# The selection's chain of sums on 32 partitions instead of 128

**Profiler page.** One profiled execution on the slowest core, in us unless ns is written; L12 is line 12 of the kernel. 1 busy time (PEld: TensorE's weight loads), 2 busy tenths in 40 slices (PEclk: granted clock), 3 DMA queues, 4 the chain that ended last, 5 costly groups with the idle time before them and its releaser, 6 DMA issues.

```text
span 1738.9 us, 25478 instructions
## 1 busy us (share of the span) xinstructions
PE 1572.0 (90%) x8462; PEld 1046.6 (60%) x8462; DVE 1097.9 (63%) x4708; ACT 518.1 (30%) x1140; POOL 208.2 (12%) x335
## 2 busy tenths in 40 slices
PE   7998997889999899789999889878999988899998
PEld 3555654567766556457767556545667755685564
DVE  4665768666557864775665776677666675545543
ACT  2336112234442212223353221323353232223220
POOL 2010001020210101020120110201300020202000
PEclk9999998889999999889999889968999998999999
DMA  8000111055311112034521101200234330662100
GB/s 326 2 25 19 38 52 49 1 180 176 131 68 37 50 38 80 25 111 159 174 79 49 55 28 63 65 1 1 97 110 159 123 100 19 209 216 72 37 31 12
DMA packets 41889, 142.03 MB, mean 82 GB/s; under 512 B 4768, under 2 KB 20128, under 8 KB 39328
## 3 DMA queue, kind: packets, MB, share of 16 engines
q1 hardware_dynamic: 38688, 132.01, 22.4%
q0 software_dynamic: 3072, 8.39, 1.4%
HBM read 124.26 MB, written 16.12 MB: 81 GB/s over the span
## 4 chain that ended last, share of the span: by engine, by line
PE 58%; DVE 13%; ACT 3%; issue 3%; DMA 2%; POOL 2%; SPq 0%; DVEq 0%; POOLq 0%; ACTq 0%
PE ps L552 38%; PE ps L706 2%; PE ps L729 2%; PE ps L640 2%; PE ps L655 2%; DVE small L1753 2%; PE ps L844 1%; PE ps L567 1%; PE ps L689 1%; DVE two L1862 1%; PE ps L916 1%; ACT one L1538 1%; PE ps L1033 1%; POOL slots_in L1443 1%; DMA ring<-in_experts 1%
## 5 line engine op out<-in xcount | busy, mean ns | idle before, releaser
L552 PE MATMUL ps<-xnT,ring 128*128 128x512 f32 x576 | 275.9, 630 | 12.5 <-DVE xnT L1747 5.2
L552 PEld LDWEIGHTS ps<-xnT,ring 128*128 128x128 f32 x576 | 113.5, 203 | 144.6 <-issue 135.0
L1538 ACT ACTIVATE one<-ps,small 128x288 f32<-128x288 f32 (+2 forms) x256 | 104.9, 459 | 232.9 <-DVE small L1921 232.9
L552 PE MATMUL ps<-ring,two 128*128 128x256 f32 x516 | 129.6, 393 | 1.1 <-issue 0.9
L552 PE MATMUL ps<-two,ring 128*128 128x128 f32 (+1 forms) x768 | 117.6, 308 | 7.0 <-DVE two L2253 4.2
L1921 DVE CUSTOM_DVE_ANT_0 ps<-ps,constb 128x288 f32<-128x288 f32 (+2 forms) x256 | 99.5, 430 | 38.5 <-PE ps L640 25.4
L1946 DVE COPY one<-ps 128x512 f32<-128x512 f32 (+1 forms) x144 | 85.8, 596 | 44.1 <-PE ps L655 37.4
L552 PEld LDWEIGHTS ps<-two,ring 128*128 128x128 f32 x768 | 97.4, 199 | 21.8 <-issue 20.7
L1342 POOL TENSOR_SCALAR small<-small 128x4 f32<-128x4 f32 x44 | 13.2, 299 | 809.1 <-DVE small L1756 809.1
L552 PEld LDWEIGHTS ps<-ring,two 128*128 128x128 f32 x516 | 97.7, 198 | 20.5 <-issue 8.3
L844 PEld LDWEIGHTS ps<-small,onesk 128*128 128x128 f32 x384 | 65.0, 191 | 73.9 <-DVE small L2002 49.5
(11 more groups left out here) (340 smaller groups left out, 2906.3 us busy)
## 6 DMA issues: line engine op xcount, KB each, us to landing
ring<-in_experts SPq DMA_DIRECT2D x60, 768.0 KB, 4.4
ring<-in_first SPq DMA_DIRECT2D x16, 1024.0 KB, 4.8
ring<-in_second SPq DMA_DIRECT2D x16, 768.0 KB, 4.5
ring<-in_first SPq DMA_DIRECT2D x12, 768.0 KB, 4.3
ring<-in_wint SPq DMA_DIRECT2D x12, 768.0 KB, 4.2
two<-slots_in SPq DMA_DIRECT2D x9, 640.0 KB, 6.0
slots_out<-two SPq DMA_DIRECT2D x45, 128.0 KB, 4.4
ring<-in_second SPq DMA_DIRECT2D x8, 512.0 KB, 3.6
```

The lines of the kernel that those rows point to most:

```text
L552: ins = T.matmul(out_, lhs(k), rhs(k), start=start and k == ks[0], stop=stop and k == ks[-1])
L1538: taken(A(probs[:, slot_of(u), j, 0:WIN[qt]], psb((b, "S", u, j))[:, 0:WIN[qt]], ACT.Exp, bias=nm[:, u % 2, j:j + 1], scale=-1.0), (b, "S" ...
```

**Timings so far.**

| what | before |
|---|---|
| time, median of 3 runs | 1738.19 us (1733.1 to 1753.56) |
| the profiled execution: its time, its span | 1740.69 us, 1738.9 us |
| granted TensorE clock, mean | 0.936 |
| PE busy, PEld busy | 1572.0 us (90%), 1046.6 us |
| DVE busy, ACT busy, POOL busy | 1097.9 us (63%), 518.1 us, 208.2 us |
| chain that ended last, by engine | PE 58%, DVE 13%, ACT 3% |
| the chain's products (L844) in it | 1.4% |

**Reference program.**

```python
def coor_descent(s, k, n_iters, eps):
    logk = jnp.log(jnp.asarray(k, dtype=s.dtype))
    def step(ab, _):
        a, b = ab
        sb = (s + b) / eps
        a = eps * (logk - jax.scipy.special.logsumexp(sb, axis=-1, keepdims=True))
        b = -jax.nn.relu(s + a)
        return ((a, b), None)
    a0 = jnp.zeros_like(s[..., :1])
    b0 = -s
    (a, b), _ = jax.lax.scan(step, (a0, b0), None, length=n_iters)
    return jnp.exp((s + a + b) / eps)
...
light_out = feed_forward(x, light_gamma, light_w1, light_b1, light_w2, light_b2)
s = jnp.einsum('bnd,d->bn', x, routing_token)
effective_k = min(NUM_HEAVY * FETCH_K_RATIO, n)
scores = coor_descent(s, effective_k, N_ITERS, EPS)
sel_scores, sel_idx = jax.lax.top_k(scores, NUM_HEAVY)
```

**Change tried.** The scores of a batch are also spread so that each of 32 partitions holds 16 of them: one multiplication of the score row by an identity mask, one reduction. The steps work on these, and the product that sums over the partitions takes a 32x32 part of the constant matrix (in every twelfth step 32 rows and 128 columns, as all partitions need its logarithm). The scalars' room grows, and both order strings are new (the same pieces, woven in another order).

```diff
-WEAVE = ("sfsfssffsfffsffffsssssfffsffffsfsfssfsfsfsffsfsfsfsfsssfsfsfssffsfffffssfsfsfsfsfsffsfsfsffsfsfsfffs"
...
+WEAVE = ("ffffsffsfffsfssfsffffsfffsfsffsfsfsfsfsfsffsfsfsffsfsffsfsffsfsffffsffssffsfsfssffsfsffffsffssffffffff"
...
-        SMALL = 1490
+        SMALL = 1542
...
-        ce = sm(NT)
-        ev = sm(NT)
-        jc = sm(NT)
+        s32 = sm(S // 32)
+        ce = sm(S // 32)
+        ev = sm(S // 32)
+        jc = sm(S // 32)
...
-                        ins = T.matmul(chain[:, n:n + 1], onesk[:, :], rs[:, n % 2:n % 2 + 1], start=True, stop=True)
+                        wide = P if n % ITERS == ITERS - 1 else 32
+                        ins = T.matmul(chain[0:wide, n:n + 1], onesk[0:32, 0:wide], rs[0:32, n % 2:n % 2 + 1],
+                                       start=True, stop=True)
...
-                        A(ev, ce, ACT.Exp).then_inc(ev_ready, 1)
+                        A(ev[0:32, :], ce[0:32, :], ACT.Exp).then_inc(ev_ready, 1)
...
                 V.reduce_max(nmax, krow, AX_X, negate=True).then_inc(lse_max, 1)
+
+                spread = hH[0:32, 6, :].rearrange("p (c j) -> p c j", c=32)
+                link(V.tensor_tensor(spread, srow[0:32, :].rearrange("p (c j) -> p c j", c=32),
+                                     K("ident")[0:32, 0:32].unsqueeze(2).broadcast_to([32, 32, S // 32]), ALU.mult))
+                link(V.reduce_sum(s32[0:32, :], spread.rearrange("p c j -> p j c"), AX_X))
                 yield "xt1"
...
-                    V.tensor_scalar(ce, scol, lsh[:, r % 2:r % 2 + 1], 60.0, ALU.subtract, ALU.min).then_inc(ce_ready, 1)
+                    V.tensor_scalar(ce[0:32, :], s32[0:32, :], lsh[0:32, r % 2:r % 2 + 1], 60.0, ALU.subtract,
+                                    ALU.min).then_inc(ce_ready, 1)
...
-                        level = psb(chain)[:, n - 1:n]
-                    V.tensor_scalar(jc, ev, level, 0.0, ALU.min, ALU.add,
-                                    accum_out=rs[:, n % 2:n % 2 + 1]).then_inc(rowsum_ready, 1)
+                        level = psb(chain)[0:32, n - 1:n]
+                    V.tensor_scalar(jc[0:32, :], ev[0:32, :], level, 0.0, ALU.min, ALU.add,
+                                    accum_out=rs[0:32, n % 2:n % 2 + 1]).then_inc(rowsum_ready, 1)
```

More of the change, by code:

```diff
@@ L141 @@
 SECOND += [f"m{m}" for m in range(6)] + ["y70", "y71"]
-WEAVE = ("sfsfssffsfffsffffsssssfffsffffsfsfssfsfsfsffsfsfsfsfsssfsfsfssffsfffffssfsfsfsfsfsffsfsfsffsfsfsfffs"
[L143 to L149, removed]
+WEAVE = ("ffffsffsfffsfssfsffffsfffsfsffsfsfsfsfsffsfsfsffsfsffsfsffsfsffffsffssffsfsfssffsfsffffsffssffffffff"
+         "sffsfsffsfsffsffffsfffsffffsffsfsffsfffffffffsfsfssfsfffsfsfsssfsffsfsffsffssfsffsfsfsfsfsfsffsfsfsf"
+         "sfsfsfsffsfsffsffssfsffsffsffsfssssssfss")
+END = ("fffffsffsffsfssfsffffsfffsfsffsfffsfsffsfsfffsfsffsfffsfsffffsffsfffsfsffsffssfffsfffsffffffsfffffss"
+       "fffffffffffffssffffsfsfffffffffffsffsffffffffffffsffsffsffffffffffsfsfsfsfsfsfffsfsffffffffffffsssff"
+       "sfssffsssfffssfssffffffsssfsffffsffffffffsfsfssfsffffsffsffsffsffsffsffsfffsfsffffssfffffsfsfsfsfsff"
+       "ffsffsfsfsfffsffsffsffffffffffffff")
 assert WEAVE.count("f") == len(FIRST) and WEAVE.count("s") == len(SECOND)
```

**Estimate beforehand.** The prediction took TensorE, busy for 90% of the span, to bound the kernel. Its sum was 1738 - 19 (smaller loads) + 2 (VectorE's sums) + 3 (added passes) = 1724 us, with a range of 1702 to 1746.

**Outcome.** Change in run time: +1.9%.

| what | before | after |
|---|---|---|
| time, median | 1744.06 us (1733.1 to 1753.56, 4 runs) | 1777.34 us (1775.04 to 1781.37, 4 runs) |
| ratio, 95% interval | | 1.0186 (1.0147 to 1.0225) |
| span of the profiled execution | 1738.9 us | 1779.5 us |
| granted TensorE clock, mean | 0.936 | 0.916 |
| PE busy, PE idle | 1572.0 us, 166.9 us | 1617.1 us, 162.4 us |

What follows compares the result with a forecast made beforehand.

Steps and rivals of the forecast that it cites:

- the start of the sum: The time of the whole kernel before the change, from which the forecast counted savings and costs: 1738 us.
- The new order counted as nothing: Weaving the two batches' work in another order: taken as no gain or loss, with several microseconds of spread.
- A smaller weight load saves 0.10 us in each of 192 steps: In the chain's products, loads of 32 instead of 128 columns: 0.10 us saved a step with overlap, 19 us in all.
- the tight step that the prediction had read: A chain step in a tight stretch, from one weight load at 166.97 to the next at 167.68: read as 0.70 us.
- The load for other work began 0.22 us after the chain's: In a tight stretch of the chain: from this gap, a chain product was said to hold TensorE for about 0.22 us.
- VectorE's sums over 16 instead of 4 elements: VectorE's sum in each chain step: 0.01 us more a step where it is on the path, 2 us in all.
- two added passes: VectorE's two passes over 512 elements in each batch: 4 x 1.4 = 5.5 us, half taken as exposed, 3 us.
- The strongest way to the other side: Around the chain: little saved, new order opens TensorE waits and lowers its clock, some 1755 us; slower by over 1%: 0.16.

**Why the prediction was wrong.**

The prediction was 1724 us, slightly faster; measured were 1777 us, 1.9% slower than the kernel before. The main cause is the new order of the two batches' work, which had been counted as nothing. The kernel before with nothing but the new order strings took 1764.4 us against 1746.8 us (ratio 1.0122), and the change with the old strings put back took only 1757.5 us (1.0045). The second cause is the small product, from which the gain was expected and which turned out a loss. Part of the distance is the start of the sum: it took 1738 us, the median of three executions, for the kernel before, which later had a mean of 1746.7 us over 26.

Below, "at equal clock" means the difference that is left after each execution's time at half clock (1.2 instead of 2.4 GHz) is allowed for, at 0.34 us for each microsecond of it; that price is the common slope over 66 executions of eight kernels.

- **The new order counted as nothing, with several microseconds of spread.** This step failed, and it is the largest: 17.6 us between the means of the kernel before and the same with the new order (1746.7 and 1764.3). The order takes the dense products of the expert tiles, which belong to the second half of the batch before, out of attention. In attention TensorE works in short bursts between VectorE's and ScalarE's parts; after 21 us in which it was busy for 17 us, the granted clock fell to half and stayed there for nearly all of the 35 us that followed. The attention of the second batch had 31 us at half clock before and 68 us with nothing but the new order. Over the whole span the executions had 37 us more at half clock, as other stretches had less. Executions of one and the same kernel, whose times follow their clock, put a price on that: 0.34 us for each microsecond at half clock, so an estimated 12.6 us. The other 4.9 us of the order are there at equal clock; no run here takes them apart.
- **A smaller weight load saves 0.10 us in each of 192 steps, 19 us in all.** This step had the wrong sign. Where TensorE had nothing under way when the chain's load came, a step fell from 0.73 to 0.56 us, more than expected. But where other products still ran, the tight step that the prediction had read, beside two products of 256 columns, went from 0.71 to 0.78 us (0.70 in the prediction is a slip of reading). It was also a rare kind: with the orders of before in both, the 75 steps beside two such products had a median of 0.79 us with the old chain and 0.78 with the new one, and the 50 beside two of 512 columns 1.08 and 1.20 us. In the kernel before, the chain's weight load starts while the other products still run; with the 32x32 part it starts only as they end. With the 128x128 product put back, and the rest of the new chain kept, the tight steps were 0.71 and 1.08 us again and the kernel 7.5 us faster at equal clock. With products of 32 rows and 128 columns they were 0.94 and 1.36 us and the kernel 25.5 us slower than with 32x32. The Trainium skill says in "TensorEngine Tiling (Array Packing)", Key Properties, that changing the tiling mode drains TensorE; these runs agree, with these sizes.
- **The load for other work began 0.22 us after the chain's, so that is what the chain's product holds TensorE for.** The reading of the row was right and what was made of it was not: a load of 32 columns elsewhere (122 ns) stood between loads of the same form, so it says what the load takes, not what it costs among loads of 128x128. With the 32x32 product the next load followed after 0.15 us, and this saving was given back ahead of the chain's load.
- **VectorE's sums over 16 instead of 4 elements, 2 us; two added passes, 3 us exposed of 5.5.** The sign was right and the size too high. The sums took the same 219 ns, so that term was nothing; the two passes took 0.67 and 1.01 us, 6.7 us over four batches. Together with ScalarE's part on 32 partitions they cost 2.0 us (1.0 to 3.0) at equal clock, not 5.
- **The strongest way to the other side: the load isn't what limits a step, the new order opens waits and lowers the clock, 1755 us.** The first part held: where other products ran, the smaller load saved nothing. The lower clock came. New waits did not: TensorE's idle time fell from 166.9 to 162.4 us in the profiled executions while its busy time rose from 1572.0 to 1617.1. The price was set too low, since the case held little saving and no loss in the chain.

The terms, between the means: 17.6 us of order and 8.3 us of the new chain make 25.9 us of the 31.1 us. The new chain's 8.3 us are 7.5 us of the product's form and 2.0 us of VectorE's part at equal clock, less about 1.3 us for 4 us less at half clock. The remaining 5.2 us appear only with both together, and they go with the clock: the changed kernel had 52 us more at half clock, the two halves of the change by themselves 37 more and 4 less, while at equal clock the halves (4.9 and 9.5 us) already make more than the whole (13.5 us). Why the clock falls further with both stays open.

That it is the missing dense work that lets the clock fall in attention is read from the traces and not proved by itself. Two added products of 512 bf16 columns before the scores of twelve of attention's units gave back 35 us at half clock in the mean of four executions, but next to none in the attention of the one profiled, and their own 16.5 us of work ate the gain. For it speaks the first batch, whose attention (36 units, each a pair of heads and a block of queries) runs alone with three such products ahead of each unit's scores: its units 12 to 35 took 55.5 us and had no half clock, where the second batch's had 44 us of it in 87.6 us.

The Trainium skill, "TensorE: Matmul & The Clock Gate", Terms, puts the penalty at about the throttled time times 1 - K/N, where K of N clock pulses pass, so one half at half clock. Measured here was less, 0.34 us (0.32 to 0.36) for each microsecond.

**What to carry to other kernels.**

A small product saves time where TensorE has nothing else under way; between full 128x128 products it can cost more than the full one, so look at the form of its neighbours before counting its weight load as saved. When two streams of work are woven, moving the dense one out of the sparse one can lower TensorE's clock there (here from 31 to 68 us at half clock in one attention): look at the granted clock in each stretch before moving it. Before taking one step as the measure of all, count how many steps are of its kind. Before calling a difference of half a per cent a loss or a gain, compare executions at the same granted clock.

**What the runs showed of the hardware.**

- The time of one and the same kernel follows its granted clock closely: 1733.4 us at 0.943, 1757.1 us at 0.923 in the kernel before, 1742.9 us at 0.942 and 1768.2 us at 0.922 with the new chain in the old order.
- In the tight steps beside two full products of 256 columns, a product of 32 rows and 128 columns is dearer than one of 32x32 (0.94 against 0.78 us a step), and both are dearer than 128x128 (0.71 us), though the load of the 32x128 form takes about as long (184 ns) as the full one (191 ns).
- VectorE took 219 ns for a sum over 4 elements on 128 partitions and over 16 on 32. A reduction of 32x512 elements to 32x16 with a stride took 1010 ns, one of 128x512 in order 686 ns.
